# Sorting scatters in runs of five, each run begun when the one before it has landed

## What was changed

`HALF` is 10, so `RUN` is 5. After the fifth and the tenth scatter of a half, GpSimd waits until the semaphore of the half shows that all the half's scatters so far have landed; `sem_inc` on `carrier` is an instruction that nothing waits for.

```diff
     FEW = 2
+    RUN = HALF // 2
     TAKE = 2
...
             with g.Fori(0, C2) as c:
                 for hf in range(2):
                     g.wait_ge(S.landed[hf], c * 48 + 48)
                     g.sem_inc(qr["carrier"], 1)
                     for t in range(HALF):
                         g.indirect_dma_start(out=S.sorted, out_offset=bass.IndirectOffsetOnAxis(ap=to[:, hf, t:t + 1], axis=0),
                                              in_=load[:, hf, t, :], in_offset=None).then_inc(qr[f"sc{hf}"], 16)
+                        if t % RUN == RUN - 1:
+                            g.wait_ge(qr[f"sc{hf}"], c * (16 * HALF) + 16 * (t + 1))
+                            g.sem_inc(qr["carrier"], 1)
```

## The program it belongs to

```python
edge_index = jnp.stack([src, dst])
# third layer
message = relu(node_feats[edge_index[1]] + edge_feats)          # 100000 x 64
message_reduce = segment_sum(message, edge_index[0], num_segments=3125)
h = (1.0 + eps) * node_feats + message_reduce
x = relu(layernorm(h @ W1 + b1) * ln_g + ln_b) @ W2 + b2
```

## The kernel as it stood

| | before |
|---|---|
| median of 3 runs | 2874.65 us (2871.56 to 2876.12) |
| the profiled execution: its time, its span | 2875.1 us, 2873.4 us |
| GpSimd (POOL) busy | 1640.8 us, 57% of the span |
| VectorE (DVE) busy | 2221.2 us, 77% |
| TensorE (PE) busy | 1779.3 us, 62% |
| scatters of the sort (line 1241) | 800, first at 1336.4 us, last at 2475.6 us of the span |

### Its profile

The page is one execution under the profiler, slowest core; times in us unless marked ns, Lnnn a source line. Parts: engine busy times, 40 slices in busy tenths (PEclk is TensorE's granted clock), DMA queues, the critical chain, the costliest instruction groups (busy, mean ns, idle before and its releaser), DMA issues. The chain is left out here.

```text
span 2873.4 us, 58297 instructions
## 1 busy us (share of the span) xinstructions
PE 1779.3 (62%) x16222; PEld 1319.3 (46%) x16222; DVE 2221.2 (77%) x4872; ACT 1126.0 (39%) x3658; POOL 1640.8 (57%) x1665
## 2 busy tenths in 40 slices
PE   6856665666665666563878787466666634452787
PEld 4644444444444444442537577355555523342322
DVE  7888899989988998893843333599988845569898
ACT  1225565656565656562532220011111100067444
POOL 1026666666666666665477777777777777300000
PEclk8975556556656566655868999688877866755899
DMA  7952222222222222225622223444566553300000
GB/s 206 364 190 53 51 55 51 55 51 55 53 53 51 55 54 53 53 53 183 201 68 62 59 59 76 117 129 129 174 179 184 171 153 102 94 12 0 1 0 11
DMA packets 399308, 267.12 MB, mean 93 GB/s; under 512 B 321456, under 2 KB 349293, under 8 KB 399073
## 3 DMA queue, kind: packets, MB, share of 16 engines
q1 hardware_dynamic: 306278, 87.81, 14.3%
q10 hardware_dynamic: 41472, 118.96, 11.5%
q0 software_dynamic: 51488, 59.40, 8.2%
HBM read 158.59 MB, written 107.47 MB: 93 GB/s over the span
## 5 line engine op out<-in xcount | busy, mean ns | idle before, releaser
L1241 POOL DMA_INDIRECT sorted_edges<-r_load,r_to x800 | 848.1, 1060 | 292.7 <-issue 238.8
L807 POOL DMA_INDIRECT hsrc<-h,edges x808 | 770.9, 954 | 356.8 <-issue 207.9
L1031 PE MATMUL ps<-rwin,there 120*125 120x256 bf16 x800 | 177.5, 395 | 260.2 <-DVE there L850 260.2
L1555 ACT ACTIVATE w_work<-w_work 128x384 f32<-128x384 f32 (+1 forms) x160 | 85.8, 536 | 597.6 <-DVE w_work L1756 457.8
L1049 PE MATMUL ps<-hot,lo 125*128 125x400 bf16 (+2 forms) x1000 | 265.1, 445 | 50.0 <-DVE hot L866 49.5
L1031 PEld LDWEIGHTS ps<-rwin,there 120*125 120x125 bf16 x800 | 139.9, 202 | 297.9 <-issue 297.9
L875 DVE TENSOR_TENSOR prod<-ps,hsrc 125x1024 f32<-125x1024 f32 x200 | 243.0, 1215 | 42.3 <-DVE at L897 35.0
L1419 PE MATMUL ps<-w_work 128*128 128x64 bf16 x1000 | 131.7, 210 | 227.5 <-DVE R L1764 226.0
L1004 PE MATMUL ps<-AO,hsrc 125*64 125x64 f32 x1616 | 195.9, 316 | 121.0 <-DVE AO L930 120.6
L968 ACT ACTIVATE prod<-prod 125x64 f32<-125x64 f32 x800 | 194.2, 245 | 174.0 <-DVE prod L875 174.0
L1004 PEld LDWEIGHTS ps<-AO,hsrc 125*64 125x64 f32 x1616 | 179.9, 224 | 156.4 <-issue 156.4
(11 more groups left out here) (412 smaller groups left out, 3855.6 us busy)
## 6 DMA issues: line engine op xcount, KB each, us to landing
w_work<-sorted_edges ACTq DMA_DIRECT2D x42, 1000.0 KB
r_load<-in_edge_attr_dram SPq DMA_DIRECT2D x80, 312.5 KB
dstrow<-dst_rows SPq DMA_DIRECT2D x101, 234.4 KB
sorted_edges<-A ACTq DMA_DIRECT2D x10, 2000.0 KB, 9.8
A<-counts SPq DMA_DIRECT2D x12, 1600.0 KB
counts<-A ACTq DMA_DIRECT2D x4, 4000.0 KB, 31.5
sorted_edges<-A ACTq DMA_DIRECT2D x15, 1000.0 KB, 9.5
hsrc<-h,edges POOLq DMA_INDIRECT x808, 2.5
```

What stands on the lines that cost most here:

```text
L807: g.indirect_dma_start(out=hsrc[:, s, t, :], out_offset=None, in_=S.h0[:, :], in_offset=bass.IndirectOffsetOnAxis(ap=edges.bitcast(I32)[:, ...
L1031: mm = pe.matmul(S.ps[0:TP, t * 256:(t + 1) * 256], there[:, t * TP:(t + 1) * TP], rwin[:, s, :], start=True, stop=True, skip_group_check= ...
L1241: g.indirect_dma_start(out=S.sorted, out_offset=bass.IndirectOffsetOnAxis(ap=to[:, hf, t:t + 1], axis=0), in_=load[:, hf, t, :], in_offset ...
```

## A guess before measuring

The sort on GpSimd was taken to set the end. 160 waits at 1.5 us (240 us) plus 30 us for crowded stretches, less about 10 at most, gave about +265 to +275 us: 3147 us, range 3095 to 3240.

## On the chip

Slower: a run takes 11.4% more time than it did.

| | before | after |
|---|---|---|
| median of 8 runs | 2872.47 us (2871.56 to 2876.12) | 3199.95 us (3192.94 to 3202.11) |
| ratio to before, 95% interval | | 1.1136 (1.1123 to 1.1148) |
| span of the profiled execution | 2873.4 us | 3200.3 us |
| first and last scatter start at | 1336.4 and 2475.6 us | 1335.8 and 2802.4 us |

What follows compares the result with a forecast made beforehand.

Steps and rivals of the forecast that it cites:

- the sort sets the end: GpSimd's 800 scatters: about 395 us after them is serial, so a later sort end moves the kernel's end about the same.
- each wait has its own price: GpSimd's scatter stream: 160 added waits, four per chunk, each adding about 1.5 us, 240 us in all.
- What a wait costs: At each added GpSimd wait: about 1.5 us, plus 0.2 us on average for crowded stretches.
- The 1.5 us: Landing after a half's last scatter: SyncE began the reload 1.5 us after that scatter ended.
- The 0.3 us: GpSimd after a landing: it needs only its usual 0.3 us for the next issue.
- The 0.2 us: Stretches where chunks and counts load beside the scatters: slower landing, 0.2 us per wait on average, 30 us in all.
- about 10 us from shorter waits for reloaded halves: GpSimd's 53.9 us of reload waits: slower halves give reloads time, saving about 10 us at most beside the first long wait.
- The other side: Scatter issue: shorter queues return 0.09 us times 800, 75 us, and reload waits; time near 2870 us; within 0.2%: chance 0.02.

## Looking back

### Why the prediction was right, and which term was short

The change stops GpSimd after every fifth scatter of a sort until the scatters have landed. 3147 us were predicted, with 3095 to 3240 as the range; 3199.95 were measured. The main cause of the loss is what the prediction said: 160 new waits on an engine that issued almost without a gap and whose last scatter sets the end. GpSimd's idle time ahead of the scatters grew from 292.7 to 635.3 us, the issues themselves got 15.1 us shorter, and the sum is the 327.5 us by which the kernel became slower.

That the sort sets the end: right. From the end of the last scatter to the end of the span it is 396.9 us before and after. With the waits in the first 20 of 40 chunks alone the kernel took 3037.57 us, 162.7 us over the kernel before and half of the loss for half of the waits, though those chunks were sorted at a time at which, in the kernel before, the messages still had sorted chunks in store. GpSimd's loop waits for loads and landings alone and never for the messages, so a delay early in it is still there at its end.

That each wait has its own price: right. One wait after ten scatters, 80 in all, made the kernel 172.1 us slower (2.15 us each), 160 waits 327.5 us (2.05 each), 400 waits 926.9 us (2.32 each). The instructions cost almost nothing: with all 160 waits in place but asking for something that had already landed, the kernel took 1.0012 times the time before (1.0002 to 1.0021).

What a wait costs: this term was short. The prediction took 1.5 us for the landing, let GpSimd go on after its usual 0.3 us, which cancels against the 0.3 us it had before, and added 0.2 us for crowded stretches: 1.7 us, 272 us in all. The 1.5 us were right: in the trace after, the reload that waits for the same landings was issued 1.5 us after the tenth scatter's end, the median of 78 halves. The 0.3 us were not. It is the gap between two issues in a row; at the end of a half, GpSimd began 0.65 or 0.98 us after SyncE had acted on the same landings. Undisturbed, a wait left 2.05 us of idle time inside a half, 2.16 at the end of a chunk's first half and 2.44 at the end of its second, 2.17 on average and 1.87 more than the 0.30 before, against 1.5 predicted. The 0.2 us were too little as well: leaving out the one of 19.3 us, which ended with a reload, the waits took 2.65 us on average (418.7 us over 158, added up from the timeline), 0.48 above the undisturbed price. All 27 waits inside a half that began while SyncE was still issuing a reload were among the long ones. So a wait cost 2.35 us net, against 1.7 predicted: 371 us for 158 of them.

What gave some of it back: the prediction named about 10 us from shorter waits for reloaded halves, beside the first long one, and its 3147 us, 272 over the time before, take nothing off. The first long wait shrank from 36.8 to 19.3 us, by 17.5. At the places of the other 158 waits the kernel before was already idle for 10.8 us more than 158 gaps of 0.30, which the new waits swallowed, and the issues became 15.1 us shorter: 371 less 17.5, 10.8 and 15.1 is about 328 us, and so the loss is 2.05 us per wait and not 2.35. The two errors, a wait too cheap and too little given back, partly cancelled: with nothing given back the time would have been about 3244 us, just above the range, so that the time lay inside it is in part luck.

The other side did not come. Shorter queues were to free the issues of their excess over the median, 75 us at the most; the issues became 15.1 us shorter. Being issued back to back does not make the excess by itself: in the kernel before, the 357 scatters ahead of ScalarE's first load of a sorted chunk, at 1841.8 us, stand as close as the others and hold about 15 us of it, the 443 after it about 60 us.

### What to carry to other kernels

Where an engine issues transfers without a gap and its last one sets the end, a wait for landing inside the stream costs the landing and the new start each time, here 2.03 to 2.32 us of the kernel's time per wait, and an early one is paid as a late one is. Count such waits, and take the price from a place in the trace where another engine already waits for the same landing; then add what the issuing engine needs to start from a stop, which the gap between two issues in a row does not show. A wait that was already met cost next to nothing (160 of them made the time 1.0012 times as long). Look also at what other engines issue when the wait begins: inside a half, the waits that began while SyncE issued a reload took 2.59 us or more, undisturbed ones 2.05.

### What the runs showed of the hardware

A scatter of 128 rows of 320 bytes (125 of edges and 3 to fill the partitions), written to device memory, keeps GpSimd for 0.97 us, and SyncE saw it landed about 1.5 us after that in quiet stretches, 2.5 us from the start. At the end of a half the idle time of a wait was mostly 2.16 us (first half) or 2.44 us (second half) whether two, five or ten scatters had been issued since the wait before it.

The Trainium skill, "DMA: Bandwidth & Descriptors", section "Anatomy of one DMA — SWDGE (gpsimd) path", gives a transfer issued by GpSimd a fixed cost of about 2.0 us, most of it the receipt for the last write, and little that grows with 40 KB; by its formula that is 2.0 + 40960 / 436000, an estimate of 2.1 us. The trace agrees in kind, with 2.5 us from the start of the scatter to SyncE's next issue as the measured number, and a price that did not grow with the number of scatters waited for; no run changed the bytes of a scatter.

Not expected was the new start: 0.65 us, in other places 0.98, from SyncE's issue to GpSimd's next scatter, where issues in a row are 0.30 us apart. The two sizes go by the place in the program: 0.65 at the end of a chunk's first half, 0.98 at the end of its second, where GpSimd's loop turns. What the new start consists of was not tried.

A wait that begins while SyncE issues a reload is longer: with a wait after every second scatter, all 79 such waits inside a half took at least 3.15 us, and the one at the same place without a reload 2.04. A reload whose issue is over does not do this: with a wait after every fifth, most of the waits that began less than 2 us after such an issue took 2.03 to 2.07 us. That is read from where the waits stand; no run took the reloads away, and some long waits stand elsewhere (15 of 53 inside a half with a wait after every fifth), whose cause is open.
